# A selective-scan and feed-forward layer in float32: the order of GpSimd's transfer issues

**Profiler page.** The page is one execution under the profiler, slowest core; times in us unless marked ns, Lnnn a source line. Parts: engine busy times, 40 slices in busy tenths (PEclk is TensorE's granted clock), DMA queues, the critical chain, the costliest instruction groups (busy, mean ns, idle before and its releaser), DMA issues. The chain is left out here.

```text
span 3565.9 us, 27890 instructions
## 1 busy us (share of the span) xinstructions
PE 3334.5 (94%) x8600; PEld 1634.9 (46%) x8600; DVE 3185.0 (89%) x2607; ACT 1873.6 (53%) x3635; POOL 442.8 (12%) x580
## 2 busy tenths in 40 slices
PE   8899999899999999999999999999999968787878
PEld 3344444344444455444444445444444534343436
DVE  3259999999969999999986999999999899999995
ACT  2155545476736544457764644547676544444441
POOL 0000101111101010111111101111211111111110
PEclk9999999999999999999999999999999989898989
DMA  3245555767767566687765756586867755676676
GB/s 127 99 159 155 158 157 143 208 176 188 193 169 208 157 179 168 164 229 191 193 192 151 204 162 177 153 226 183 202 174 205 202 151 151 151 208 159 168 181 182
DMA packets 239523, 624.26 MB, mean 175 GB/s; under 512 B 32400, under 2 KB 87696, under 8 KB 235280
## 3 DMA queue, kind: packets, MB, share of 16 engines
q0 software_dynamic: 68608, 212.11, 30.4%
q1 hardware_dynamic: 147152, 341.16, 28.8%
q10 hardware_dynamic: 23616, 69.22, 5.3%
HBM read 389.35 MB, written 105.12 MB: 139 GB/s over the span
## 5 line engine op out<-in xcount | busy, mean ns | idle before, releaser
L379 PE MATMUL pm<-xn,wts 128*128 128x512 f32 x3968 | 1748.6, 599 | 50.2 <-ACT hid L604 20.4
L379 PEld LDWEIGHTS pm<-xn,wts 128*128 128x128 f32 x3968 | 757.5, 192 | 1010.9 <-issue 979.4
L832 DVE TENSOR_TENSOR_SCAN work<-decay,work 128x1028 f32<-128x1028 f32 x512 | 1162.4, 2291 | 15.1 <-ACT decay L548 6.5
L379 PE MATMUL pm<-hid,wts 128*128 128x512 f32 x2048 | 905.5, 601 | 113.8 <-ACT hid L614 113.0
L548 ACT ACTIVATE decay<-unit,aneg 128x256 f32<-128x256 f32 x2048 | 858.4, 496 | 126.4 <-DVE work L832 123.6
L379 PEld LDWEIGHTS pm<-hid,wts 128*128 128x128 f32 x2048 | 392.7, 193 | 616.2 <-issue 498.9
L840 DVE TENSOR_TENSOR work<-work,cbc 128x2048 f32<-128x2048 f32 x256 | 587.0, 2293 | 37.4 <-DMA cbc<-bc_d 10.9
L823 DVE TENSOR_TENSOR work<-bbc,dtu 128x2048 f32<-128x2048 f32 x256 | 586.0, 2289 | 5.5 <-DMA work<-work 1.0
L1041 POOL DMA_DIRECT2D work<-work x255 | 222.7, 873 | 2636.1 <-DVE carry L842 2609.1
L379 PE MATMUL p_out<-yin,wts 128*128 128x256 f32 x1824 | 406.1, 381 | 6.6 <-issue 6.6
L379 PEld LDWEIGHTS p_out<-yin,wts 128*128 128x128 f32 x1824 | 348.3, 191 | 79.0 <-issue 34.0
(11 more groups left out here) (115 smaller groups left out, 1923.3 us busy)
## 6 DMA issues: line engine op xcount, KB each, us to landing
wts<-in_w SPq DMA_DIRECT2D x256, 512.0 KB, 4.5
work<-work POOLq DMA_DIRECT2D x255, 514.0 KB, 5.3
wts<-in_w_o SPq DMA_DIRECT2D x128, 512.0 KB, 3.9
unit<-spill SPq DMA_DIRECT2D x128, 384.0 KB, 4.4
wts<-in_w_x SPq DMA_DIRECT2D x64, 512.0 KB, 4.0
wts<-in_w_g SPq DMA_DIRECT2D x64, 512.0 KB, 4.1
g_d<-stage POOLq DMA_DIRECT2D x128, 256.0 KB, 7.5
spill<-ut ACTq DMA_DIRECT2D x120, 256.0 KB, 4.1
```

What stands on the lines that cost most here:

```text
L379: mm = pe.matmul(out, lhsT=wts[:, n % NW, k], rhs=rhs[:, k], start=start and k == 0, stop=stop and k == 7)
L832: dve.tensor_tensor_scan(flat, decay[:, n % 2].rearrange("p n t -> p (n t)"), flat, 0.0, ALU.mult, ALU.add).then_inc(decay_free, 1)
```

**Timings so far.**

| what | value |
|---|---|
| time, median of 3 (lowest, highest) | 3570.76 us (3569.24, 3572.52) |
| profiled execution: time, span | 3567.71 us, 3565.9 us |
| mean granted TensorE clock, share of full | 0.969 |
| busy: PE, DVE | 3334.5 us (94%), 3185.0 us (89%) |
| busy: ACT, POOL | 1873.6 us (53%), 442.8 us (12%) |
| ACT idle before L631 (output tile), for a staged store | 167.1 us, 21 times |
| POOL idle before L1041 (add_pair), for VectorE's carry | 2609.1 us, 252 times |
| issue to landing, median: add_pair, partial store | 5.3 us, 7.5 us |

**Task.**

```python
x = layernorm(hidden)                       # (2, 1024, 1024)
proj = x @ W_in.T                           # conv input and gate, 2048 channels each
u = silu(causal_conv4(proj_x) + conv_b)
ts, Bm, Cm = rms(split(u @ W_x.T))          # 64, 16 and 16 columns
dt = softplus(ts @ W_dt.T + b_dt)
state = state * exp(dt * A) + (dt * u) * Bm # scan over 1024 tokens, 16 states
y = sum_n(state * Cm) + u * D
s = (y * silu(gate)) @ W_out.T
g = silu(gelu(x @ W1 + b1) @ W2 + b2)       # 4096 hidden
out = hidden + s * g
```

**Change tried.** Within a step, GpSimd issues the stores of staged tiles ahead of the addition that stood before them. Three pieces of its stream change places; the other engines' streams stay as they are.

```diff
                     late = late_before(h, i)
-                    add_pair(U0, 0)
                     if prev[0] >= 0 and prev[1] % 4 >= 2:
                         store_partial(*prev, 3)
                     if 0 < prev[0] < NH - 1:
                         store_out(*prev)
+                    add_pair(U0, 0)
                     if combine_job(h, i):
                         load_gx(*combine_job(h, i))
                     add_pair(U0, 1)
                     if dt_job(h, i):
                         store_dt(*dt_job(h, i), 0)
-                    add_pair(U1, 0)
                     if i % 4 >= 2:
                         store_partial(h, i, 0)
-                    if U1 < NH * DT - 1:
-                        add_pair(U1, 1)
+                    add_pair(U1, 0)
                     if i % 4 >= 2:
                         store_partial(h, i, 1)
                         store_partial(h, i, 2)
+                    if U1 < NH * DT - 1:
+                        add_pair(U1, 1)
```

**Estimate beforehand.** TensorE was taken to set the pace until about 2,700 us and VectorE from 2,900 us. Gains of 4.6, 3.4 and 3 us, together 11, took 3570.8 to 3560 us, with 3552 to 3569 us in 8 cases of 10.

**After the run.** The edit hardly moved the run time (-0.28%).

| what | before | after |
|---|---|---|
| time, median of 7 runs each (lowest, highest) | 3570.76 us (3567.23, 3572.99) | 3560.05 us (3557.33, 3564.09) |
| ratio, with its 95% interval | | 0.9972, 0.9960 to 0.9983 |
| profiled execution: time, span | 3567.71 us, 3565.9 us | 3564.09 us, 3562.1 us |
| ACT idle, all engines' busy times | 167.1 us before the output tiles | 0 there; busy times within 1.2 us |

The change saves 10.7 us, 0.3%. The profiled execution of the changed kernel is the slowest of its seven runs, so its span is only 3.8 us shorter; the stretches in it must be compared, not the ends.

The account below looks back on a forecast made before the run.

Parts of the forecast that it names:

- the very last step: Last step: with partial sum 0's store issued near 3486, ScalarE's wait before evacuating the last tile should vanish: 4.6 us.
- The start of the half h = 6: There the broadcast of C costs VectorE 7.8 us; two 256 KB stores leave that crowd, an estimated gain of 3 us.
- The start of the half h = 7: Start of the last half: VectorE loses 1.4 us to a late decay and about 2.0 us to C's broadcast: 3.4 us.
- The decay term: Start of the last half: VectorE's 1.4 us loss to a late decay, counted as saved.
- The broadcast term: Start of the last half: about 2.0 us of VectorE's wait for C, shared with two stores, counted as saved.
- the same three places: Last step, 4.6 us; start of the last half, 3.4 us; start of the half before, 3 us; together 11 us.
- the TensorE-bound part: Until about 2,700 us, where TensorE sets the pace: ScalarE coming earlier to its next work buys nothing.
- The way to the other side: VectorE-bound part: unevacuated tiles' stores block additions, 1 us in each of 16 steps, about 3576 us; slower by over 0.2%: 0.06.
- some 12 us for both: Slack of an adding transfer behind up to two stores: its 5.3 us landing has some 12 us before VectorE reads it.

**Why the forecast of 3560 us held, and which of its terms did not.**

The main cause of the 10.7 us, about half of what the traces account for, is one wait of 4.6 us in the very last step. ScalarE had to put its last feed-forward tile into a staging buffer whose store GpSimd had not yet issued, because in its queue an adding transfer stood in front, which waited for VectorE. TensorE's closing products, about 60 us without a gap to the end, start 0.3 us after that tile has left its accumulator. With that one pair of issues swapped in that one step, and all else as before, the wait was gone and the kernel took 3561.85 us against 3568.17 us, 0.9982 of the time before (0.9972 to 0.9991). In the traces, the stretch from the last step of the half h = 5 to the first closing product, in which VectorE sets the pace, took 727.2 us against 731.8 us: 4.6 us less, the size of the wait. TensorE's idle time in front of the closing products fell from 10.4 us to 6.5 us with the whole change. The forecast had the term at 4.6 us, and it held.

**The start of the half h = 6, forecast 3 us from two stores leaving a crowded time: held.** VectorE waits there for a 1 MB broadcast of C. The stores of two partial sums, 256 KB each, used to be issued 2.1 us ahead of that broadcast (2776.02 against 2778.13); now they go out 15 and 11 us ahead (2768.83 and 2772.78 against 2783.70). The wait fell from 7.80 to 5.06 us, 2.7 us. With only those two stores moved, in the last step of h = 5 alone, it was 5.09 us, so nothing else is needed. The size was partly luck: the forecast's 8.66 MB in 30 us are 289 GB/s, at which the two stores' 0.52 MB would take 1.8 us, not 3. Over all kernels the wait was 7.2 to 7.8 us in the four with the old order there and 5.0 to 5.1 us in the four with the new. This agrees with the Trainium skill, "DMA: Bandwidth & Descriptors", section "Queues, rings and completion order", by which each transfer engine goes round-robin between the queues that have work, so that ScalarE's broadcast and GpSimd's stores share the same engines: the broadcast took 15.9 us from its issue to VectorE's use with the stores beside it, and 13.1 and 13.2 us without (the changed kernel, and the one with these two stores moved).

**The start of the half h = 7, forecast 3.4 us: the term that was mis-sized; it gave 1.4 us.** The forecast added a late decay of 1.4 us and a wait of 2.0 us for the same kind of broadcast, and took both as gone. The decay term held: ScalarE had waited 13.24 us for a buffer ahead of those decay factors, and with the wait gone VectorE did not stop there. The broadcast term did not: 1.99 us before, 2.06 us after. VectorE's rows at that place, kernel before and then after:

```profile
3154.60 2.29 DVE L840 TENSOR_TENSOR work<-work,cbc 128x2048 f32<-128x2048 f32 x1 [1.99 <-DMA cbc<-bc_d]
3160.78 2.30 DVE L832 TENSOR_TENSOR_SCAN work<-decay,work 128x1028 f32<-128x1028 f32 x1 [1.39 <-ACT decay L548]
```

```profile
3157.51 2.29 DVE L840 TENSOR_TENSOR work<-work,cbc 128x2048 f32<-128x2048 f32 x1 [2.06 <-DMA cbc<-bc_d]
3162.11 2.30 DVE L832 TENSOR_TENSOR_SCAN work<-decay,work 128x1028 f32<-128x1028 f32 x1
```

The forecast had this wait as the work of two stores beside the broadcast. In the kernel before they were issued 4.4 us behind it, and in the changed one two others stand in their place, 4.1 and 4.7 us behind it. These are GpSimd's rows around the broadcasts of C (issued at 3141.82 before and 3145.01 after), kernel before and then after:

```profile
3146.27 2.10 POOL L1052 DMA_DIRECT2D g_d<-stage  x2
```

```profile
3149.11 1.20 POOL L1052 DMA_DIRECT2D g_d<-stage  x1
3149.66 1.23 POOL L1057 DMA_DIRECT2D s_d<-stage  x1
```

But the new stores don't set the wait either. In the traces of the partly changed kernels it was 0, 0, 0 and 3.8 us with the old order in these steps, and 2.5 and 0 us with the new, as the broadcast landed 8.8 to 13.8 us after its issue. What makes it vary no run here isolates; that it depends on the order of the stores is not shown. Where it was 0, VectorE waited 1.2 to 1.7 us for an addition right behind. All its waits at this place together were 3.0 to 4.1 us in the five kernels with the old order there and 1.2 to 2.5 us in the three with the new, which bears out a gain near the 1.4 us of the decay and not 3.4 us.

**The sum.** The forecast was 4.6 + 3.4 + 3 = 11 us. The traces give 4.6 + 1.4 + 2.7 = 8.7 us for the same three places, and 9.1 us for the stretch that holds them. The measured 10.7 us has an interval of about 6.1 to 14.3 us (0.9983 and 0.9960 of 3570.76), so 8.7 us lies within it. One term of the forecast was 2.0 us too large, and the measured time came out 1.6 to 2.0 us better than the traces account for: that the forecast met the median owes something to luck.

**That the TensorE-bound part gives nothing: held.** ScalarE lost 167.1 us of waits before the output tiles, 21 of them, and the time did not follow. With the new order in all steps except five (the last of h = 5, 6 and 7 and the first of h = 6 and 7, which hold the three places), 149 us of the waits were gone and the kernel took 0.9996 of the time before (0.9987 to 1.0005). With the new order in those five steps alone, 143 us of waits were still there and it took 0.9973 (0.9964 to 0.9982), the whole gain. Most of the relief came back on ScalarE itself, as longer idle time before its next jobs. These rows of the page (busy us, mean ns, then idle us before them) have 126.4, 601.6 and 228.6 us of idle in the kernel before; after:

```profile
L548 ACT ACTIVATE decay<-unit,aneg 128x256 f32<-128x256 f32 x2048 | 859.0, 496 | 148.0 <-DVE work L832 144.9
...
L540 ACT ACTIVATE work<-carry 128x8 f32<-128x8 f32 x192 | 41.0, 214 | 693.5 <-issue 350.9
...
L537 ACT ACTIVATE work<-zeros 128x8 f32<-128x8 f32 x64 | 13.8, 216 | 247.9 <-DVE yin L887 128.2
```

That is 21.6 + 91.9 + 19.3 = 133 us of the 167: ScalarE arrives sooner and waits for VectorE or for an addition instead.

**The way to the other side, a store that blocks the addition behind it: it happens, and costs next to nothing here.** The forecast priced it at 1 us in each of the 16 steps of the part in which VectorE sets the pace, and gave 3576 us for it; that is 16 us on top of 3560 and keeps the 11 us as saved, while with nothing saved the 16 us would have made 3587 us. GpSimd now does stand in front of stores whose tile is not evacuated yet, for 109.9 + 51.8 + 66.6 = 228 us in all, where before it was 1.0 us. GpSimd's waits in the changed kernel, whole span:

```profile
POOL g_d L1052 <- ACT stage L622: 109.9, 31, 11.0
...
POOL s_d L1057 <- ACT stage L631: 66.6, 22, 5.8
POOL g_d L1050 <- ACT stage L622: 51.8, 9, 14.8
```

Almost all of it is in the part in which TensorE sets the pace. From 2,776 us on it is 12.2 us in five waits, the longest 3.1 us. Output tiles are staged from the second step of h = 1 to the first of h = 7, 48 in all, so the last half has only the one left over at its start. GpSimd's waits from 2,776 to 3,504 us, changed kernel:

```profile
POOL s_d L1057 <- ACT stage L631: 10.7, 4, 3.1
...
POOL g_d L1052 <- ACT stage L622: 1.5, 1, 1.5
```

VectorE's waits for an addition stayed at 0.4 us there, once, as before. In the kernel with the new order in all but the five steps they were 2.9 us, in two kernels with the old order in nearly all steps 1.9 and 2.2 us, so a cost of up to 0.7 us is not excluded. The slack leaves room for it: an addition lands 5.3 us after its issue (median), and VectorE needs its buffer again 9.6 us after the addition could be issued for the second part of a unit and 12.9 us after for the first (kernel before: 3260.96 to 3270.52 and 3248.46 to 3261.32, from the end of the carry's row to the `DVE L823` that writes the same buffer); the forecast had some 12 us for both. A wait of GpSimd of up to 3.1 us fits in between. That such waits stay short because the tile and VectorE's next decay factors come from the same in-order stream of ScalarE is my reading of the code, and no run tests it.

**What to carry to other kernels.**

In a queue that issues transfers in order, put a transfer whose buffer someone waits for ahead of one that has slack, and price the move by the few places where the waiting engine feeds the engine that sets the pace: here 5 of 64 steps gave all of it that could be measured, and 149 us of removed waits elsewhere gave nothing measurable. Look first at the handovers, the last step before a long closing run and the start of each stage, where a wait has no later slack to vanish into. When a transfer leaves a crowded time, check in more than one trace that the wait was its work, and what moves up into its place, before counting the gain.

**What the runs showed of the hardware that was not expected.**

The row of a GpSimd transfer says how long its issue takes, not when the data is there: an addition has 0.87 us in its row and lands 5.3 us after issue (median, 255 of them). The Trainium skill, "Perfetto Trace Analysis", section "DMA Instruction — SWDGE (GPSIMD)", says the same, that the end in the profile is when the descriptors are written. In the crowd at the start of h = 6 the spread is wide: the same kind of 256 KB store that lands after a median of 7.5 us over the span took 11.4 and 15.9 us there.

Executions of one kernel differ by up to 11.1 us (3563.83 to 3574.93 us in 33 runs of the kernel before), while a stretch between two fixed points of the VectorE-bound part repeats to about 1 us: it took 726.5 us with the new order in the last step, and 727.2 us with only one swap in that step. Single waits in it vary more and partly cancel: one wait for a broadcast was 0 to 3.8 us in kernels with the same order around it, and where it was 0 an addition was waited for instead. For a change of 0.3%, a stretch between two fixed points of a trace told more than the time of the whole.
